# Six pairs turned by one write and one read each, first loads ahead of the first row, and a wait before TensorE's last branch

## The chip, the cores and the metric

The kernel runs on one NeuronCore of one Trainium2 chip. The metric is device time in microseconds, the median of several executions; smaller is better. Traces come from one profiled execution.

## The reference

One transformer layer on x of 16 sequences x 256 rows x 128 columns, all in float32, with layer norms without gain or bias around both halves:

```python
def ref(x, Wq, bq, Wk, bk, Wv, bv, w_gate, w_up, w_down):
    x = x + ln(attn(ln(x)))          # one head: softmax(Q K^T / sqrt(128)) V
    x = x + ln(ffn(ln(x)))
    return x
def ffn(x):                          # int32 weights, 384 hidden, scaled by 1/127
    return (silu(x @ wg.T) * (x @ wu.T)) @ wd.T
```

## The kernel before

Each engine has its own instruction list, and semaphores tie the lists together; the order on each engine is written out by hand.

**Attention phase.** It runs over the 16 sequences b (two tiles of 128 rows each), pipelined so that each step i on TensorE does scores of sequence i+1, transposes of the probabilities of i, projections of i+2 and the attention product of i (`step_a`, L1144). Sequences 0 to 4 are near: VectorE normalises their rows (`normalise1`, L786) and TensorE transposes them (`transpose_xn`, L1078). Sequences 5 to 15 are far: their transposed x is loaded from memory (`load_xT`, three loads), and only the row scales 1/sigma have to be brought across. For that VectorE takes statistics, GpSimd makes the powers (`far_power`, L436), and SyncE writes each group's scales to memory as a row and reads it back as a broadcast over all partitions (`spread_rstd`, L331: wait for the powers, write, wait for the write, read). VectorE then multiplies (`scale_xT`, L797, line L809). There are six such groups; the first has one sequence, the others two. The broadcast row is read by VectorE with a step of twice the number of sequences in its group.

SyncE issues in order: x in six loads with the biases between, xT load 0, spreads 0 and 1, xT load 1, the integer gate and up weights (`wguT_int`), spread 2, xT load 2, the down weights, spreads 3 to 5. All go through one DMA queue.

GpSimd casts the integer weights between its attention steps (`cast_ffn_weight`, L489, after steps 3, 5 and 7). In between it makes the powers that the attention norms and the residual `residual1` (L847, line L853) wait for.

**Feed-forward phase.** It runs over 8 pairs of sequences, m = 0 to 7 (512 rows, four tiles). VectorE normalises the pair (`normalise2`, L879); it has to be transposed before TensorE can use it. For pairs 0 to 2 (`m < TURNED`, TURNED = 3) TensorE transposes the four tiles (`transpose_xn2`, L1155, line L1164). For pairs 3 to 7 VectorE turns 32 x 32 blocks (`transpose_blocks`, L894, line L901), and SyncE moves the blocks into place through memory (`turn_blocks`, L358): four writes of 64 KB in 512-byte pieces, a wait for them, and one read of 256 KB in rows of 2 KB. ScalarE then makes a rounded high part (`xn2T_hi_out`, line L608), VectorE the rest as a low part (`xn2T_lo_out`, line L909), and TensorE multiplies both with the gate and up weights in three chunks (`gate_up`, line L1177). VectorE multiplies silu(gate) and up (`hidden_chunk`, line L919), TensorE makes the down product (`down`, line L1195), ScalarE its mean squares (line L637), GpSimd the power of the variance (line L483), and VectorE, partly ScalarE and GpSimd, the last residual (`residual2`, line L948), which SyncE stores.

On VectorE one step of this phase runs: hidden chunks 0 and 1 of pair m, low part of m+1, residual of m-2, hidden chunk 2 of m, then pair m+3 normalised and turned. On TensorE: gate and up chunks 0 and 1 of m, transposes of m+1 if it is not turned, half of the down product of m-1, chunk 2 of m, the other half.

**The seam.** Between the phases both are mixed (`seam` on ScalarE and VectorE, `seam_a` and `seam_b` on TensorE). VectorE normalises pairs 0, 1, 3 (and turns 3), then hidden chunks of pair 0 and the low part of pair 1, then normalises pair 2, then hidden chunks of pair 1 with the residuals of sequences 14 and 15 and the low part of pair 2, then pair 4. `gate_up(m, c)` waits for the hidden product two chunks before.

**The end.** The last pairs are stored in parts (`halves`, L280): pair 6 in two halves, pair 7 as a half and two single tiles, the last tile by ScalarE's own queue. The variance of pair 7's first part is made by VectorE (`last_variances`, L922) ahead of the last tile of pair 6.

TensorE's program holds the feed-forward phase twice, under a branch on a flag (L1238): with two passes where the weights are exact in their high part (as here), and with four passes else. At the end of the first body a branch jumps over the second.

Of the kernel before, what the change touches and what calls it, by code (L numbers as in the profile page):

```python
# [6 lines left out]
def sandwich_block(nc, x_in, xT_in, wqkv_in, bqkv_in, wguT_in, wdT_in, rstd_rows, xn2_rows, out):  # L7
# [11 lines left out]
    ALU = mybir.AluOpType  # L19
# [5 lines left out]
    P = 128  # L25
# [7 lines left out]
    Q = 32  # L33
    TURNED = 3
# [13 lines left out]
    with ctx:  # L48
# [160 lines left out]
        xn2_turned_ready = sem("xn2_turned_ready")  # L209
        blocks_ready = sem("blocks_ready")  # L210
# [110 lines left out]
        def _(sp):  # L321
# [25 lines left out]
            load_xT(0)  # L347
            spread_rstd(0)
            spread_rstd(1)
            load_xT(1)  # L350
            sp.dma_start(wguT_int[:], wguT_in).then_inc(wgu_loaded, 16)
            spread_rstd(2)
            load_xT(2)
            sp.dma_start(wdT_int[:], wdT_in).then_inc(wd_loaded, 16)
            for g in range(3, len(FAR_GROUPS)):
                spread_rstd(g)

            def turn_blocks(m, u):  # L358

                sp.wait_ge(blocks_ready, m - TURNED + 1)  # L360
                row = xn2_rows[m - TURNED]
                for b in range(P // Q):
                    sp.dma_start(row.rearrange("(c q) (b e) -> b q c e", q=Q, b=P // Q)[b],  # L363
                                 xn2_blocks[b * Q:(b + 1) * Q, u].rearrange("q c k e -> q c (k e)")).then_inc(blocks_stored, 16)
                sp.wait_ge(blocks_stored, (m - TURNED + 1) * 64)
                if m >= TURNED + 2:
                    sp.wait_ge(xn2T_ready, m - 1)
                sp.dma_start(xn2T_all[:, u], row).then_inc(xn2T_landed[u], 16)
# [18 lines left out]
            turn_blocks(TURNED, TURNED % 2)  # L387
            for m in range(NM):
                if m + TURNED + 1 < NM:
                    turn_blocks(m + TURNED + 1, (m + TURNED + 1) % 2)  # L390
                store(m, m % 2)
# [308 lines left out]
        def _(dve):  # L700
# [85 lines left out]
            def normalise1(b, u, tiles_of_step=range(J)):  # L786
# [4 lines left out]
                for j in tiles_of_step:  # L791
                    last = nc.vector.tensor_scalar(xn[:, u, j], x_sb[:, bass.ds(b * J + j, 1), :], mv1[:, u, j, 0:1],
                                                   rstd_all[:, u, LN1, j:j + 1], ALU.subtract, ALU.mult)
                if J - 1 in tiles_of_step:
                    last.then_inc(xn_ready, 1)
# [83 lines left out]
            def normalise2(m, u):  # L879
# [8 lines left out]
                for k in range(FK):  # L888
                    t = bass.ds(m * FK + k, 1)
                    last = nc.vector.tensor_scalar(xn2[:, m % 3, k:k + 1], x1_sb[:, t, :], neg_mean[:, t], rstd2[:, t],  # L890
                                                   ALU.add, ALU.mult)
                last.then_inc(xn2_ready if m < TURNED else xn2_turned_ready, 1)

            def transpose_blocks(m, u):  # L894
# [4 lines left out]
                if m >= TURNED + 2:  # L899
                    dve.wait_ge(blocks_stored, (m - 1 - TURNED) * 64)  # L900
# [32 lines left out]
            def residual2(m, u):  # L933
# [5 lines left out]
                for n, half in enumerate(halves(m)):  # L939
# [3 lines left out]
                    for k in half:  # L943
                        if k in added_tiles(m):
                            continue
                        if m == NM - 2 and k == FK - 1:
                            last_variances(NM - 1, 1 - u, (0,))
# [5 lines left out]
            def step_b(m, u):  # L953
                hidden_chunk(m, 0, u, (u * HC + 0) % 2)
# [4 lines left out]
                normalise2(m + 3, 1 - u)  # L959
                transpose_blocks(m + 3, 1 - u)  # L960
# [46 lines left out]
            def seam():  # L1007
# [14 lines left out]
                normalise2(3, 1)  # L1022
                transpose_blocks(3, 1)
# [4 lines left out]
                normalise2(2, 0)  # L1028
# [7 lines left out]
                normalise2(4, 0)  # L1036
                transpose_blocks(4, 0)
# [8 lines left out]
        def _(pe):  # L1046
# [31 lines left out]
            def transpose_xn(b, u):  # L1078
# [3 lines left out]
                pe.wait_ge(xn_ready, b + 1)  # L1082
                if b >= 1:
                    pe.wait_ge(xnT_ready, b)
                for j in range(J):
                    last = nc.tensor.transpose(bank_t[:, j * P:(j + 1) * P], xn[:, u, j], ident[:])
# [151 lines left out]
            with pe.If(lo_used == 0):  # L1238
                seam_b(exact_hi=True)
                run_phase_b(pe, partial(step_b, exact_hi=True))  # L1240
            with pe.Else():
# [33 lines left out]
```

## Time and profile before

| | |
|---|---|
| time, median of 3 runs | 116.86 us (116.27 to 117.06) |
| profiled execution: its own time | 115.46 us |
| its span, first to last instruction | 113.7 us |
| TensorE's granted clock | 0.999 |
| TensorE busy | 104.5 us, 92% of the span |
| VectorE busy | 89.4 us, 79% |
| ScalarE busy | 84.5 us, 74% |
| GpSimd busy | 57.3 us, 50% |
| DMA: bytes moved, mean rate | 10.67 MB, 94 GB/s |

The busy shares are means over stages that differ: what a change is worth is read in its own stage. PE is TensorE's matrix product and PEld its weight load, DVE VectorE, ACT ScalarE, POOL GpSimd, SP SyncE; a q behind a name is the engine's instruction sequencer, where DMA issues and branches stand. All times are in us from the start of the span, unless marked ns.

### The profile page before, as it was taken

What the parts mean: (1) busy time and instruction counts of PE and PEld (TensorE: products, weight loads), DVE (VectorE), ACT (ScalarE), POOL (GpSimd) and SP (SyncE); (2) the same over time, 40 slices, a digit from 0 to 9 for tenths busy, and PEclk for the clock granted to TensorE, in tenths of its full rate; (3) what the DMA queues carried; (4) which work ended last, traced back from release to release, by engine and by line L of the source; (5) the groups of instructions that cost most, each with busy time, mean ns of one, the idle gap of its engine ahead of it and who ended that gap; (6) DMA issues with size and microseconds to landing.
All of it is one profiled execution on the core that took longest, in us unless ns stands there. A gap on an engine that the chain in (4) does not pass through costs nothing.

```text
span 113.7 us, 2467 instructions
## 1 busy us (share of the span) xinstructions
PE 104.5 (92%) x691; PEld 93.2 (82%) x691; DVE 89.4 (79%) x287; ACT 84.5 (74%) x320; POOL 57.3 (50%) x125
## 2 busy tenths in 40 slices
PE   6979999996999999999999999999999999999900
PEld 6868799995788999999997768898989898989900
DVE  0798995738789899899989989989999964737360
ACT  5533787994889999898989999867676757586510
POOL 4373656360887869554336118852433323342860
PEclk9999999999999999999999999999999999999999
DMA  2897005487582320320000033033536342502241
GB/s 87 269 337 253 3 0 41 21 136 274 49 297 22 81 80 13 49 46 3 6 0 0 0 92 92 6 81 108 157 103 190 106 138 66 169 3 90 98 137 53
DMA packets 10846, 10.67 MB, mean 94 GB/s; under 512 B 1872, under 2 KB 9040, under 8 KB 10832
## 3 DMA queue, kind: packets, MB, share of 16 engines
q1 hardware_dynamic: 10544, 10.24, 34.1%
q10 hardware_dynamic: 288, 0.26, 0.7%
q8 instruction: 7, 0.11, 0.4%
q14 instruction: 7, 0.06, 0.2%
HBM read 7.08 MB, written 3.42 MB: 92 GB/s over the span
## 4 chain that ended last, share of the span: by engine, by line
PE 33%; DMA 23%; DVE 17%; ACT 7%; POOL 7%; issue 6%; SPq 4%; POOLq 0%; DVEq 0%; ACTq 0%
DMA rstd_rows<-rstd_far 7%; DMA rstd_bc<-rstd_rows 7%; PE bank_o L1140 6%; DVE xn L890 6%; DMA xn_rows<-xn_blocks 4%; SPq L363 4%; PE bank_k L1116 4%; PE bank_q L1097 3%; PE bank_v L1103 3%; PE bank_p L1129 3%; DVE xn_blocks L901 3%; DMA xn2T_all<-xn_rows 2%; PE bank_p L1195 2%; DMA x_sb<-in_L_attn_x 2%; POOL rs_y L483 2%
## 5 line engine op out<-in xcount | busy, mean ns | idle before, releaser
L465 POOL TENSOR_TENSOR rstd_all<-var_all,minus_half 128x4 f32<-128x4 f32 (+1 forms) x23 | 21.8, 949 | 6.8 <-ACT square_o L537 2.9
L1140 PE MATMUL bank_o<-cv,pT 128*128 128x129 f32 x128 | 17.9, 282 | 0.5 <-ACT pT L575 0.4
L1140 PEld LDWEIGHTS bank_o<-cv,pT 128*128 128x128 f32 x128 | 15.5, 191 | 1.5 <-ACT pT L575 1.5
L548 ACT ACTIVATE square_x<-x_sb,neg_mean 128x128 f32<-128x128 f32 x32 | 12.5, 401 | 0.0
L1195 PEld LDWEIGHTS bank_o<-wdT,hid 128*128 128x128 f32 x96 | 11.8, 191 | 0.6
L486 POOL TENSOR_TENSOR y_out<-y_out,x_sb 128x256 f32<-128x256 f32 x6 | 4.4, 729 | 15.5 <-ACT y_out L618 15.5
L1195 PE MATMUL bank_o<-wdT,hid 128*128 128x128 f32 x96 | 11.8, 275 | 0.0
L575 ACT ACTIVATE pT<-bank_p 128x512 f32<-128x512 f32 x16 | 9.6, 598 | 2.4 <-PE bank_p L1129 2.4
L1097 PE MATMUL bank_q<-xnT,wqk_bias 128*128 128x256 f32 x32 | 9.9, 390 | 1.2 <-DVE xnT L809 0.9
L1195 PEld LDWEIGHTS bank_p<-wdT,hid 128*128 128x128 f32 x84 | 10.4, 192 | 0.5
L919 DVE SCALAR_TENSOR_TENSOR hid<-silu_g,bank_k 128x512 f32<-128x512 f32 x12 | 8.2, 685 | 3.1 <-ACT silu_g L627 3.0
L1195 PE MATMUL bank_p<-wdT,hid 128*128 128x128 f32 x84 | 10.5, 275 | 0.0
L1103 PEld LDWEIGHTS bank_v<-wcv_bias,xnT 128*128 128x128 f32 x64 | 9.6, 191 | 1.1 <-DVE cv L844 0.3
L919 DVE SCALAR_TENSOR_TENSOR hid<-silu_g,bank_s 128x512 f32<-128x512 f32 x12 | 8.2, 684 | 2.6 <-ACT silu_g L627 2.5
L890 DVE TENSOR_SCALAR xn<-x_sb,neg_mean,rstd 128x128 f32<-128x128 f32 x32 | 10.2, 382 | 0.0
L853 DVE SCALAR_TENSOR_TENSOR x_sb<-bank_o,rstd_all,x_sb 128x128 f32<-128x128 f32 x32 | 9.6, 342 | 0.7 <-POOL rstd_all L465 0.7
L1103 PE MATMUL bank_v<-wcv_bias,xnT 128*128 128x129 f32 x64 | 9.8, 276 | 0.0
L1129 PE MATMUL bank_p<-ident,probs 128*128 128x128 f32 x64 | 9.7, 274 | 0.1
L483 POOL TENSOR_TENSOR rs_y<-ve_y,minus_half 128x4 f32<-128x4 f32 (+2 forms) x11 | 9.2, 845 | 1.2 <-DVE ve_y L930 0.5
L809 DVE TENSOR_TENSOR xnT<-xT_sb,rstd_bc 128x256 f32<-128x256 f32 x11 | 6.7, 612 | 3.8 <-DMA rstd_bc<-rstd_rows 2.7
L566 ACT ACTIVATE qwT<-bank_q,wqk_bias 128x256 f32<-128x256 f32 x16 | 7.6, 472 | 2.7 <-PE bank_q L1097 2.7
L1129 PEld LDWEIGHTS bank_p<-ident,probs 128*128 128x128 f32 x64 | 7.7, 141 | 2.1 <-ACT probs L585 0.7
(131 smaller groups left out, 273.2 us busy)
## 6 DMA issues: line engine op xcount, KB each, us to landing
x_sb<-in_L_attn_x SPq DMA_DIRECT2D x3, 512.0 KB, 6.2
out_x<-y_out SPq DMA_DIRECT2D x6, 256.0 KB, 2.6
rstd_bc<-rstd_rows SPq DMA_DIRECT2D x5, 256.0 KB, 4.2
xn_rows<-xn_blocks SPq DMA_DIRECT2D x20, 64.0 KB, 1.8
xn2T_all<-xn_rows SPq DMA_DIRECT2D x5, 256.0 KB, 2.7
xT_sb<-in_L_attn_xT SPq DMA_DIRECT2D x2, 512.0 KB, 5.5
xT_sb<-in_L_attn_xT SPq DMA_DIRECT2D x1, 384.0 KB, 7.5
wguT_int<-in_L_ffn_w_gate_upT SPq DMA_DIRECT2D x1, 384.0 KB, 6.3
```

The source lines that it names most:

```text
L465: nc.gpsimd.tensor_tensor(rstd, var, minus_half[:, 0:var.shape[1]], ALU.pow).then_inc(rstd_ready, 1)
L483: nc.gpsimd.tensor_tensor(rs_y[:, u, at], ve_y[:, u, at], minus_half[:, at], ALU.pow).then_inc(rs_y_ready, 1)
L548: last = nc.scalar.activation(square_x[:, u, j:j + 1], x1_sb[:, t, :], ACT.Square, bias=neg_mean[:, t], accum_out=ssq_x[:, u, j:j + 1])
L575: nc.scalar.activation(pT[:, u], bank_p[:].rearrange("p (t s) -> p t s", t=J), ACT.Copy).then_inc(pT_ready, 1)
L853: last = nc.vector.scalar_tensor_tensor(x1_sb[:, bass.ds(b * J + j, 1), :], bank_o[u][:, j * (D + 1):j * (D + 1) + D].unsqueeze(1), rstd_a ...
L890: last = nc.vector.tensor_scalar(xn2[:, m % 3, k:k + 1], x1_sb[:, t, :], neg_mean[:, t], rstd2[:, t], ALU.add, ALU.mult)
L919: nc.vector.scalar_tensor_tensor(hid[:, u, c], silu_g[:, par], W_SCALE * W_SCALE * XN2_SCALE, bank_u[par][:], ALU.mult, ALU.mult).then_inc ...
L1097: nc.tensor.matmul(bank_q[:, 0:S], wqk_bias[:, 0:D], xnT[:, u], start=True, stop=True).then_inc(qw_ps, 1)
L1103: last = nc.tensor.matmul(bank_v[:, j * (D + 1):(j + 1) * (D + 1)], xnT[:, u, j * P:(j + 1) * P], wcv_bias[:, 0], start=True, stop=True)
L1129: last = nc.tensor.transpose(bank_p[:, at:at + P], probs[:, u, j, t * P:(t + 1) * P], ident[:])
L1140: last = nc.tensor.matmul(bank_o[u][:, j * (D + 1):(j + 1) * (D + 1)], pT[:, u, t, j * P:(j + 1) * P], cv[:, u, t, 1:D + 2], start=(t == 0 ...
L1195: last = nc.tensor.matmul(y_tile(m, u, k), hid[:, u, c, k * P:(k + 1) * P], wdT[:, c], start=(c == 0), stop=(c == HC - 1))
```

## The change

- `TURNED` is 2: pair 2 is turned by VectorE and DMA as well, so six pairs are, and TensorE transposes pairs 0 and 1 only.
- A turned pair goes to memory in one write of 256 KB (each partition 2 KB, in one piece) and comes back in one read whose pieces are 512 bytes; before, the write was four DMAs of 512-byte pieces and the read had rows of 2 KB. For this the 128 columns come in another order (column q of block c at place 4q + c), which the gate and up weights, reordered on the host, follow. Pairs 0 and 1, which TensorE transposes, are brought into that order by the write of `normalise2`, so with a step of four floats; from pair 2 on the normalised tile stays contiguous.
- On VectorE the seam normalises and turns pair 2 where pair 3 stood, and pair 3 where pair 2 was only normalised. Pair 4 moves from the seam's end to the front of the next step, and each step's normalising and turning with it.
- SyncE issues xT load 1 and the gate and up weights right behind xT load 0, ahead of spreads 0 and 1; xT load 2 and the down weights come ahead of spread 2.
- TensorE transposes the first sequence's first tile once that tile is normalised (a new semaphore), and waits for the second only then.
- At the end, the variance of pair 7's first part is made one y_out earlier on VectorE.
- TensorE waits for the mean squares of pair 7's first part before it reaches the branch that jumps over the second body.

The diff's core (buffer sizes and wait counts that only follow TURNED are left out):

```diff
-    TURNED = 3
+    TURNED = 2
...
             load_xT(0)
+            load_xT(1)
+            sp.dma_start(wguT_int[:], wguT_in).then_inc(wgu_loaded, 16)
             spread_rstd(0)
             spread_rstd(1)
-            load_xT(1)
-            sp.dma_start(wguT_int[:], wguT_in).then_inc(wgu_loaded, 16)
-            spread_rstd(2)
             load_xT(2)
             sp.dma_start(wdT_int[:], wdT_in).then_inc(wd_loaded, 16)
-            for g in range(3, len(FAR_GROUPS)):
+            for g in range(2, len(FAR_GROUPS)):
                 spread_rstd(g)
...
-                row = xn2_rows[m - TURNED]
-                for b in range(P // Q):
-                    sp.dma_start(row.rearrange("(c q) (b e) -> b q c e", q=Q, b=P // Q)[b],
-                                 xn2_blocks[b * Q:(b + 1) * Q, u].rearrange("q c k e -> q c (k e)")).then_inc(blocks_stored, 16)
-                sp.wait_ge(blocks_stored, (m - TURNED + 1) * 64)
+                rows = xn2_rows[m - TURNED]
+                sp.dma_start(rows, xn2_blocks[:, u].rearrange("p c k e -> p (c k e)")).then_inc(blocks_stored, 16)
+                sp.wait_ge(blocks_stored, (m - TURNED + 1) * 16)
                 if m >= TURNED + 2:
                     sp.wait_ge(xn2T_ready, m - 1)
-                sp.dma_start(xn2T_all[:, u], row).then_inc(xn2T_landed[u], 16)
+                sp.dma_start(xn2T_all[:, u].rearrange("d (b f) -> d b f", b=P // Q),
+                             rows.rearrange("(b q) (c f) -> (q c) b f", b=P // Q, c=D // Q)).then_inc(xn2T_landed[u], 16)
...
-            turn_blocks(TURNED, TURNED % 2)
+            turn_blocks(2, 0)
+            turn_blocks(3, 1)
...
+                    if isinstance(b, int) and b == 0 and j == 0:
+                        last.then_inc(first_tile_ready, 1)
...
+                    if m < TURNED:
+                        to = to.rearrange("p (q c) -> p c q", q=Q)
+                    else:
+                        to = to.rearrange("p (c q) -> p c q", q=Q)
+                    last = nc.vector.tensor_scalar(to, x1_sb[:, t].rearrange("p (c q) -> p c q", q=Q), neg_mean[:, t:t + 1],
+                                                   rstd2[:, t:t + 1], ALU.add, ALU.mult)
...
-                        if m == NM - 2 and k == FK - 1:
+                        if m == NM - 2 and k == FK - 2:
                             last_variances(NM - 1, 1 - u, (0,))
...
             def step_b(m, u):
+                normalise2(m + 2, u)
+                transpose_blocks(m + 2, u)
                 hidden_chunk(m, 0, u, (u * HC + 0) % 2)
...
                 hidden_chunk(m, 2, u, (u * HC + 2) % 2)
-                normalise2(m + 3, 1 - u)
-                transpose_blocks(m + 3, 1 - u)
...
                 residual1(A_END - 2, 1)
-                normalise2(3, 1)
-                transpose_blocks(3, 1)
+                normalise2(2, 0)
+                transpose_blocks(2, 0)
...
                 hidden_chunk(0, 2, 0, 0)
-                normalise2(2, 0)
+                normalise2(3, 1)
+                transpose_blocks(3, 1)
...
                 hidden_chunk(1, 2, 1, 1)
-                normalise2(4, 0)
-                transpose_blocks(4, 0)
...
-                pe.wait_ge(xn_ready, b + 1)
                 if b >= 1:
+                    pe.wait_ge(xn_ready, b + 1)
                     pe.wait_ge(xnT_ready, b)
+                else:
+                    pe.wait_ge(first_tile_ready, 1)
                 for j in range(J):
+                    if b == 0 and j == 1:
+                        pe.wait_ge(xn_ready, 1)
...
                 run_phase_b(pe, partial(step_b, exact_hi=True))
+
+                pe.wait_ge(ms_y_ready, parts_before(NM - 1) + 1)
...
+    given["L0_ffn_w_gate_upT"] = gate_up.reshape(-1, 32, *gate_up.shape[1:]).swapaxes(0, 1).reshape(gate_up.shape)
```

## Rows read from the trace of the kernel before

**Rows 1.** busy us of each engine by stretch (instructions), then clock, DMA share, GB/s

```profile
38.30:57.20 18.90, 18.90 (x135) 17.62 (x134) 17.71 (x60) 17.79 (x73) 11.50 (x23) 1.00 0.14 31
72.57:99.87 27.30, 27.30 (x184) 24.70 (x182) 22.91 (x50) 18.51 (x68) 10.57 (x18) 1.00 0.40 117
```

**Rows 2.** TensorE in order of time: start, length, line, count, [idle before]

```profile
26.77 0.70 PE L1097 MATMUL bank_q<-xnT,wqk_bias 128*128 128x256 f32 x2 [0.91 <-DVE xnT L809]
...
28.68 1.03 PE L1116 MATMUL bank_k<-xnT,qwT 128*128 128x256 f32 x4
...
32.58 1.03 PE L1116 MATMUL bank_s<-xnT,qwT 128*128 128x256 f32 x4
...
36.12 1.03 PE L1116 MATMUL bank_k<-xnT,qwT 128*128 128x256 f32 x4
```

**Rows 3.** all engines in order of time, around GpSimd's first cast

```profile
28.38 0.50 POOL L493 CAST wguT_hi<-wguT_int 128x384 fp32r<-128x384 int32 x1 [3.40 <-DMA wguT_int<-in_L_ffn_w_gate_upT]
...
28.54 0.36 DVE L835 TENSOR_TENSOR exp_bias<-neg_max,cv 128x2 f32<-128x2 f32 x1
...
30.70 0.61 DVE L853 SCALAR_TENSOR_TENSOR x_sb<-bank_o,rstd_all,x_sb 128x128 f32<-128x128 f32 x2 [0.66 <-POOL rstd_all L465]
```

**Rows 4.** SyncE's issues in order of time, the first row spread

```profile
14.34 0.34 SPq L336 DMA_DIRECT2D rstd_rows<-rstd_far  x1
```

**Rows 5.** busy time by stretch, the end of the first loads

```profile
10.00:11.00 1.00, 0.88 (x6) 0.68 (x5) 1.00 (x6) 0.47 (x1) 0.00 (x0) 1.00 0.44 167
```

**Rows 6.** in order of time, TensorE's first two transposes

```profile
6.11 0.44 PE L1086 MATMUL bank_t<-ident,xn 128*128 128x128 f32 x2 [0.54 <-DVE xn L792]
```

**Rows 7.** all engines in order of time, the seam between the phases

```profile
63.83 0.71 DVE L901 STREAM_TRANSPOSE xn_blocks<-xn 128x512 f32<-128x512 f32 x1
...
65.30 0.19 PEld L1177 LDWEIGHTS bank_q<-xn2T_hi,wguT_hi 128*128 128x128 f32 x1 [0.32 <-DVE hid L919]
...
68.40 0.68 DVE L919 SCALAR_TENSOR_TENSOR hid<-silu_g,bank_s 128x512 f32<-128x512 f32 x1
...
68.55 0.66 PE L1164 MATMUL bank_t<-ident,xn 128*128 128x128 f32 x4
...
69.57 0.60 ACT L608 ACTIVATE xn2T_hi<-bank_t 128x512 fp32r<-128x512 f32 x1
...
70.30 0.48 PE L1177 MATMUL bank_v<-xn2T_hi,wguT_hi 128*128 128x512 f32 x1
...
72.57 0.48 PE L1177 MATMUL bank_q<-xn2T_hi,wguT_hi 128*128 128x512 f32 x1
```

**Rows 8.** page, part 6: DMA issues, KB each, median us to landing

```profile
out_x<-y_out SPq DMA_DIRECT2D x6, 256.0 KB, 2.6
rstd_bc<-rstd_rows SPq DMA_DIRECT2D x5, 256.0 KB, 4.2
...
xn2T_all<-xn_rows SPq DMA_DIRECT2D x5, 256.0 KB, 2.7
```

**Rows 9.** line L809 on its own: shortest, median, longest ns, first and last start

```profile
L809 DVE TENSOR_TENSOR xnT<-xT_sb,rstd_bc x11: 425/630/648, 21.1 to 54.0; 128x256 f32<-128x256 f32 x11
```

**Rows 10.** ScalarE, VectorE and GpSimd in order of time, the last pair

```profile
107.37 0.20 ACT L637 ACTIVATION_READ_ACCUMULATOR square_y<-bank_o 128x1 f32 x1
...
107.68 0.35 DVE L948 SCALAR_TENSOR_TENSOR y_out<-bank_o,rs_y,x_sb 128x128 f32<-128x128 f32 x1 [0.33 <-POOL rs_y L483]
...
108.19 1.73 POOL L483 TENSOR_TENSOR rs_y<-ve_y,minus_half 128x2 f32<-128x2 f32 x3 [0.54 <-DVE ve_y L930]
```

**Rows 11.** the branch; DMA queues, 110.8 to 112 us; busy time by stretch

```profile
L1238 PEldq COMPARE_BRANCH  x2: 88/2086/4083, 58.5 to 106.1; - x2
...
q8 instruction: 1, 0.02, 5.5%
...
111.60:111.80 0.20, 0.00 (x0) 0.00 (x0) 0.00 (x0) 0.00 (x0) 0.00 (x0) 1.00 0.00 0
...
112.40:112.60 0.20, 0.00 (x0) 0.00 (x0) 0.00 (x0) 0.00 (x0) 0.00 (x0) 1.00 0.05 13
```

More of the change, by code:

```diff
@@ L209, in sandwich_block @@
         xn2_turned_ready = sem("xn2_turned_ready")
+        first_tile_ready = sem("first_tile_ready")
         blocks_ready = sem("blocks_ready")
@@ L385, in store @@
                                      y_out[:, m % 3, part[0]]).then_inc(out_stored[m % 3], 16)
-            turn_blocks(TURNED, TURNED % 2)
+            turn_blocks(2, 0)
+            turn_blocks(3, 1)
             for m in range(NM):
-                if m + TURNED + 1 < NM:
-                    turn_blocks(m + TURNED + 1, (m + TURNED + 1) % 2)
+                if m + 4 < NM:
+                    turn_blocks(m + 4, m % 2)
                 store(m, m % 2)
@@ L888, in normalise2 @@
                 for k in range(FK):
-                    t = bass.ds(m * FK + k, 1)
-                    last = nc.vector.tensor_scalar(xn2[:, m % 3, k:k + 1], x1_sb[:, t, :], neg_mean[:, t], rstd2[:, t],
-                                                   ALU.add, ALU.mult)
+                    t = m * FK + k
+                    to = xn2[:, m % 3, k]
+                    if m < TURNED:
[4 more added lines that the diff above has]
+                                                   rstd2[:, t:t + 1], ALU.add, ALU.mult)
                 last.then_inc(xn2_ready if m < TURNED else xn2_turned_ready, 1)
@@ L899, in transpose_blocks @@
                 if m >= TURNED + 2:
-                    dve.wait_ge(blocks_stored, (m - 1 - TURNED) * 64)
+                    dve.wait_ge(blocks_stored, (m - 1 - TURNED) * 16)
                 nc.vector.transpose(xn2_blocks[:, u].rearrange("p c k e -> p k c e"),
@@ L1262 @@
     w_down = np.asarray(inputs["L0_ffn_w_down"])
-    given["L0_ffn_w_gate_upT"] = np.stack([np.asarray(inputs["L0_ffn_w_gate"]).T, np.asarray(inputs["L0_ffn_w_up"]).T], 1)
+    gate_up = np.stack([np.asarray(inputs["L0_ffn_w_gate"]).T, np.asarray(inputs["L0_ffn_w_up"]).T], 1)
+    given["L0_ffn_w_gate_upT"] = gate_up.reshape(-1, 32, *gate_up.shape[1:]).swapaxes(0, 1).reshape(gate_up.shape)
     given["L0_ffn_w_downT"] = w_down.T.reshape(-1, 128, w_down.shape[0]).transpose(1, 0, 2)
@@ L1270 @@
     args.append(nc.dram_tensor("rstd_rows", (6, 2 * shape[1]), mybir.dt.float32, kind="Internal").ap())
-    args.append(nc.dram_tensor("xn2_rows", (5, 128, 512), mybir.dt.float32, kind="Internal").ap())
+    args.append(nc.dram_tensor("xn2_rows", (6, 128, 512), mybir.dt.float32, kind="Internal").ap())
     args.append(nc.dram_tensor("out_x", shape, mybir.dt.float32, kind="ExternalOutput").ap())
```

## The prediction

> **What bounds the kernel now.** I read the busy time by stretch first, then the order of TensorE's instructions, then what the other engines did wherever TensorE stood still, and last the end of the program. In two stretches TensorE has no gap: 18.90 us of 18.90 in the middle of the attention phase and 27.30 of 27.30 in the feed-forward phase, with VectorE at 17.71 and 22.91 [rows 1]. Whatever only makes another engine or a transfer earlier there is worth nothing. The first stretch holds six attention steps, so a step costs 3.15 us; the second holds five pairs, 5.46 each.
>
> So time can be won in four places. First, the chain at the start. Second, the steps between 26 and 36 us: the score products start at 28.68, 32.58 and 36.12, that is 3.90 and 3.54 us apart where 3.15 is the floor, 0.75 + 0.39 = 1.14 lost, after a stall of 0.91 at 26.77 [rows 2]. Third, the seam between the phases. Fourth, the tail after the last product.
>
> **Loads in front of the first row.** Before the change GpSimd stands 3.40 us, until 28.38, waiting for wguT_int before it can cast it, and its queue behind the cast holds the powers for the attention norms. Under the cast a 2-element exp_bias took 0.36 us, and the next residual waited 0.66 for rstd_all [rows 3]. With wguT_int and the second xT load issued right behind the first xT load, no wait of SyncE lies between them and the start. The move passes two row spreads. The first spread issues at 14.34 [rows 4]; at 10 to 11 us the queue is already running dry (0.44 busy at 167 GB/s, so 380 at full share) [rows 5], and the 512 + 384 KB now added take 2.4 us by that rate, so they end near 13 us, 1.3 before the spread needs the queue. If they ran at half that rate, the spread and all four rows behind it would come 1 us late.
>
> What it gives: of the 0.36 us exp_bias I take 0.2 as the cast's share (an estimate); it releases the exponentials that the first slow step waited for. The residual comes 0.66 earlier, which covers nearly the whole 0.39 of the second slow step; I take 0.35. Sum 0.55, bounds 0 and 1.14. The stall of 0.91 at 26.77 I leave in: it comes from the second broadcast row, and behind that one a 512 KB xT load still follows, as before. The third spread is now queued behind 704 KB instead of 896; with TensorE the bound after 36 us that only makes it safer.
>
> **First tile.** TensorE's first two transposes wait 0.54 for both normalised tiles and take 0.44 [rows 6]; four take 0.66 [rows 7], so one more costs 0.11. The first can now run while VectorE makes the second tile. The chain goes on through this product to the first row, so I count 0.11 (0 to 0.2). The extra wait on TensorE stands in front of the second transpose only.
>
> **Pair 2 turned by VectorE and DMA.** TensorE loses four transposes at 68.55, 4 x 0.11 = 0.45. VectorE gets one more block transpose, 0.71 us [rows 7]. The order in the seam becomes: pair 2 normalised and turned where pair 3 was, and pair 3 normalised and turned where pair 2 was only normalised. Elsewhere VectorE's order does not change: what opens a feed-forward step now is what closed the step before. So the hidden product at 68.40 moves by 0.71 and some 0.12 for the transpose's own wait (an estimate), to 69.24, and ends 0.68 later at 69.92. The gate product at 70.30 needs it; without the transposes TensorE would be there at 69.85. It waits 0.1, and 0.35 of the 0.45 stays. Next to be late is the turned pair itself. Blocks are ready at 64.54; one write of 256 KB (out_x of that size: 2.6) and a read (2.7) [rows 8] end at 69.9, where ScalarE takes the pair at 69.57 now. With 0.60 for the high part and about 0.7 for the low one (a 512-column instruction of VectorE takes 0.68 here [rows 7]) it is ready near 71.5 if VectorE is free at once, and near 71.7 behind its queue; the first product of pair 2, at 72.57 before and now at 72.22, has 0.5 to spare. The read now goes in 512-byte pieces. Its price isn't in the trace: below it is the 2.7 of the same bytes, above it the 4.2 of the slow 256 KB row broadcast [rows 8], 1.5 more, 1.0 beyond the slack. I take 2.7 to 3.1, nearest to the read of the same buffer. Three DMA issues fewer per pair and a shorter turn for pairs 3 to 7 give nothing: TensorE has no gap there [rows 1].
>
> **The new layout of pairs 0 and 1.** Their normalised tiles are written with a step of four floats (16 bytes). No row shows such a write. The nearest is the far rows' scaling, VectorE over 256 columns: 425 ns at the shortest, which is the first (its group has one sequence, so the broadcast row is read in steps of two floats), and 630 in the median of eleven, where groups of two make it steps of four [rows 9]. That is 0.8 ns a column, 0.1 us for a 128-column tile, 0.4 for a pair. Bounds: 0 and 0.8. Both pairs stand in VectorE's queue ahead of its first hidden product, for which TensorE waits 0.32 at 65.30 [rows 7], so this lies on the path. The delays of the two pairs run in parallel (one through the exponentials, one on VectorE), so I count 0.42 once, as a loss. The Trainium skill, SBUF — State Buffer, section "Door 1: The DMA port swizzle (why `[64,N]` ≈ `[32,N]`)", says that SBUF has 16-byte lines and that each access which crosses to a new line pays. By that rule a write in steps of four floats pays on every column and the loss stands; the rows show only the read, and if writes were free the sum would be 2.3. The permuted weights cost nothing on the chip. From pair 2 on the tile is contiguous again.
>
> **The tail.** The last pair's first variances move ahead of one y_out (0.35) on VectorE; GpSimd stands idle 0.54 for them and then works through three powers in a row [rows 10]. I count 0.3 (0 to 0.54).
>
> The branch at the end of TensorE's code takes 4083 ns from 106.1, where the one not taken took 88. After it, between 110.8 and 112, TensorE's instruction queue brings one piece of 0.02 MB, right among the last stores: all but a few of their packets are through before 111.60, then nothing moves, and the rest trickles until 112.6 [rows 11]. That is one DMA engine late by 1.0 us, and the program waits for it. With the new wait the branch starts when the last pair's first squares are done, 107.57 [rows 10], 1.5 us later, and the piece comes after 112.3, when the stores are through. Gain 1.0; bounds 0 (it hits other stores that matter) and 1.3. Nothing is queued behind that wait but the branch and TensorE's end.
>
> **Sum.** 0.55 + 0.11 + 0.35 - 0.42 + 0.3 + 1.0 = 1.9 us. The profiled execution took 115.46 with a span of 113.7; it becomes 113.6, span 111.8. The median of the timed runs is 1.4 above it, and on that scale the forecast is 116.86 - 1.9 = 115.0.
>
> **The rivals.**
> - *The branch gives nothing.* The fetch is only moved onto other stores, or the branch isn't held at all. For it: the piece must come at some time, and the stores of the last three parts leave over two microseconds. Against: the last stores have no packets after 111.6. Then 0.9 is left, 116.0. Chance 0.17.
> - *The seam costs more.* The 512-byte read takes 4.2, so pair 2 is ready 1.0 after TensorE wants it, or the strided writes cost 0.8. For it: ScalarE has only 0.3 before it stands waiting. Against: the same bytes, no other traffic then. Sum 0.9 to 1.5, 115.4 to 116.0. Chance 0.13.
> - *The second row comes earlier too.* Then the 0.91 at 26.77 goes as well: 114.1, with the rest of the 1.14 113.5. Against: a load of the same size follows it as before. Chance 0.08.
> - *TensorE's late end becomes the program's end (slower than before).* Place: after the last branch. If TensorE cannot finish before that second piece has come, all of it moves 1.5 us and nothing of the tail counts: 1.5 - 0.55 - 0.11 + 0.07 = 0.9 slower, 117.8. It decides once TensorE's drain ends after the last store, 111.9 in the new span. For it: the branch alone lasts 4.1 us, so it ends near 111.7. Against: before, the second piece comes when the branch is already over. The Trainium skill, Runtime: NRT & Kernel Launch, section "Instruction fetch mechanics", says a taken branch out of the loaded pages fetches its target before execution goes on, and later blocks are fetched ahead while the current one runs. By that the second piece is a block fetched ahead, which nothing waits for. Chance 0.07.
> - *The loads reach into the first spread*: 1 us late on all rows, 116.0 to 118. Chance 0.03.
>
> **How the numbers follow.** The forecast itself has 0.52, 114.2 to 115.9. A measurement of this kernel tells about 1% from no change, so faster means under 115.7, slower over 118.0. Most of the forecast's chance and all of the third rival's, with a little of the first two, is faster: 0.60. Most of the first two, the rest of the forecast and half of the fourth are within 1%: 0.31. The other half of the fourth, the fifth, and the poor ends all at once (0 + 0 - 0.65 - 0.8 + 0 + 0 = -1.45, 118.3) are slower: 0.09. The range reaches to the first two rivals together, 1.9 - 1.0 - 1.0 = -0.1, that is 116.9, and to the good ends, 1.14 + 0.2 + 0.35 + 0 + 0.54 + 1.3 = 3.5, that is 113.4; the last two rivals are left out.
>
> **What would show it.** The cast without a wait near 25 us; score products 3.15 apart from 32 us on; one write of 256 KB and one read landing within 5.7 us of the blocks; tiles of pairs 0 and 1 at some 0.44 us each; no transposes of pair 2 and its gate product without a wait; the last stores without a gap of 0.4 us in their packets. Wrong it would be if the second row still ruled until 40 us, if TensorE waits for pair 2, or if the branch outlasts the stores.

## The result, and the profile after

The changed kernel takes 113.22 us (median of 4 runs, 112.95 to 113.31) beside 116.56 for the kernel before (4 runs, 115.51 to 117.06): ratio 0.972, 95% interval 0.965 to 0.979, 3.3 us faster. I had forecast 115.0, with 113.4 as the low end: right in sign, too small in size, and outside the range. On another chip the changed kernel stayed where it was, at 113.27, while the kernel before took 117.70; on two more chips the kernel before took 117.27 and 117.51. The medians here are over all executions, while the ratios and their intervals leave out the few slow ones, over 1.5% above the fastest of their kernel.

| | before | after |
|---|---|---|
| median of timed runs | 116.56 | 113.22 |
| profiled execution (span) | 115.46 (113.7) | 113.31 (111.5) |
| timed median above the profiled one | 1.1 to 1.4 | -0.1 |

The last line matters most. The two profiled executions differ by 2.15 us, near my sum of 1.9; the rest of the 3.3 is that the kernel before usually runs slower than the one execution that I read, and the changed kernel does not.

TensorE in order of time (start, length, line, [idle before]); line 1126 is the score product that was 1116, line 1107 the projection that was 1097:

```profile
24.54 1.03 PE L1126 MATMUL bank_s<-xnT,qwT 128*128 128x256 f32 x4
26.73 0.70 PE L1107 MATMUL bank_q<-xnT,wqk_bias 128*128 128x256 f32 x2 [0.73 <-DVE xnT L811]
28.64 1.03 PE L1126 MATMUL bank_k<-xnT,qwT 128*128 128x256 f32 x4
...
32.33 1.03 PE L1126 MATMUL bank_s<-xnT,qwT 128*128 128x256 f32 x4
35.48 1.03 PE L1126 MATMUL bank_k<-xnT,qwT 128*128 128x256 f32 x4
38.63 1.03 PE L1126 MATMUL bank_s<-xnT,qwT 128*128 128x256 f32 x4
```

The score products are 3.69 us apart after 28.64, where they were 3.90, and 3.15 after 32.33, where they were 3.54 [rows 2]. The stall at 26.7 is still there. All engines around GpSimd's first cast, the same view as [rows 3]:

```profile
25.36 0.51 POOL L493 CAST wguT_hi<-wguT_int 128x384 fp32r<-128x384 int32 x1
...
28.51 0.14 DVE L837 TENSOR_TENSOR exp_bias<-neg_max,cv 128x2 f32<-128x2 f32 x1
...
29.70 0.62 DVE L855 SCALAR_TENSOR_TENSOR x_sb<-bank_o,rstd_all,x_sb 128x128 f32<-128x128 f32 x2
```

The cast no longer waits 3.40 us for its load, the exp_bias takes 0.14 instead of 0.36, and the residual follows without its 0.66 of waiting. The start and the seam, in order of time (first tile, tiles of pair 0, one turn's write and read, the first gate product of pair 2):

```profile
6.10 0.59 PE L1096 MATMUL bank_t<-ident,xn 128*128 128x128 f32 x2 [0.19 <-DVE xn L792]
...
55.09 1.17 DVE L897 TENSOR_SCALAR xn<-x_sb,neg_mean,rstd 128x128 f32<-128x128 f32 x4
...
63.93 0.32 SPq L362 DMA_DIRECT2D xn_rows<-xn_blocks  x1
65.94 0.37 SPq L366 DMA_DIRECT2D xn2T_all<-xn_rows  x1
68.94 0.64 ACT L608 ACTIVATE xn2T_hi<-xn2T_all 128x512 fp32r<-128x512 f32 x1
69.23 0.50 PE L1187 MATMUL bank_v<-xn2T_hi,wguT_hi 128*128 128x512 f32 x1
71.52 0.48 PE L1187 MATMUL bank_q<-xn2T_hi,wguT_hi 128*128 128x512 f32 x1
```

The four strided tiles of pair 0 take 1.17 us together, 0.29 each. The gate product that stood at 70.30 [rows 7] is at 69.23 and waits for nothing; pair 2 begins at 71.52. The page's list of DMA issues (KB each, median us to landing) and the busy time by stretch:

```profile
xn_rows<-xn_blocks SPq DMA_DIRECT2D x6, 256.0 KB, 2.0
xn2T_all<-xn_rows SPq DMA_DIRECT2D x6, 256.0 KB, 2.8
...
rstd_bc<-rstd_rows SPq DMA_DIRECT2D x5, 256.0 KB, 3.8
```

```profile
71.52:98.82 27.30, 27.30 (x183) 24.71 (x182) 23.95 (x51) 19.83 (x74) 11.31 (x20) 1.00 0.38 127
110.20:110.70 0.50, 0.00 (x0) 0.00 (x0) 0.00 (x0) 0.00 (x0) 0.00 (x0) 1.00 0.88 240
110.70:111.00 0.30, 0.00 (x0) 0.00 (x0) 0.00 (x0) 0.00 (x0) 0.00 (x0) 1.00 0.00 0
```

The read in 512-byte pieces takes 2.8 us (2.7 before), and the feed-forward pairs still take 5.46 us each with TensorE never idle. The tail, and the branch:

```profile
106.66 0.17 DVE L937 TENSOR_SCALAR ve_y<-ms_y 128x2 f32<-128x2 f32 x1 [0.33 <-POOL rs_y L483]
...
106.91 1.73 POOL L483 TENSOR_TENSOR rs_y<-ve_y,minus_half 128x2 f32<-128x2 f32 x3 [0.28 <-DVE ve_y L937]
...
108.68 0.35 DVE L955 SCALAR_TENSOR_TENSOR y_out<-bank_k,rs_y,x_sb 128x128 f32<-128x128 f32 x1
109.06 0.35 ACTq L695 DMA_DIRECT2D out_x<-y_out  x1
109.29 0.43 SPq L383 DMA_DIRECT2D out_x<-y_out  x1
```

```profile
L1248 PEldq COMPARE_BRANCH  x2: 88/1940/3791, 57.9 to 106.6; - x2
```

The stores run at full rate until 110.7 and leave no packet behind: from the last store's issue to the end of the span it is 111.5 - 109.29 = 2.2 us, where it was 113.7 - 110.34 = 3.4. The last store of the kernel before:

```profile
110.34 0.35 ACTq L695 DMA_DIRECT2D out_x<-y_out  x1
```

Where the 2.15 us between the two profiled executions come from, along the chain: the first load landed 0.25 later by chance (-0.25), the first tile 0.11, the steps between 24 and 36 us 0.78, the seam 0.42, the variances 0.25, then -0.22 because SyncE is still issuing another store when the last one is ready (0.87 us at 108.38; the last experiment shows why), and the end of the stores 1.15. Sum 2.24; the 0.09 over is the rounding of the spans.

### The profile page after: what moved, and what is told of

It reads as the page before. It is cut to its first block, busy times and chain, and to the rows that moved or that the text cites. A ratio compares the mean times of both kernels' runs of the same rounds, so it can differ in the third digit from the quotient of the medians.

```text
span 111.5 us, 2448 instructions
## 1 busy us (share of the span) xinstructions
PE 104.4 (94%) x687; PEld 93.5 (84%) x687; DVE 89.2 (80%) x288; ACT 84.5 (76%) x320; POOL 57.2 (51%) x125
## 4 chain that ended last, share of the span: by engine, by line
PE 60%; DMA 13%; DVE 10%; POOL 5%; ACT 4%; issue 3%; SPq 1%; POOLq 0%
PE bank_p L1205 8%; PE bank_o L1205 7%; PE bank_o L1150 7%; DMA rstd_rows<-rstd_far 6%; PE bank_q L1187 5%; PE bank_k L1187 5%; PE bank_v L1187 4%; PE bank_s L1187 4%; DMA rstd_bc<-rstd_rows 4%; PE bank_k L1126 4%; PE bank_q L1107 4%; PE bank_v L1113 4%; DMA x_sb<-in_L_attn_x 3%; PE bank_p L1139 3%; PE bank_s L1126 3%
## 5 line engine op out<-in xcount | busy, mean ns | idle before, releaser
L627 ACT ACTIVATE silu_g<-bank_q 128x512 f32<-128x512 f32 x12 | 7.3, 607 | 2.8 <-PE bank_q L1187 2.7
L434 POOL TENSOR_TENSOR var_all<-ssq_x,d_eps_col 128x2 f32<-128x2 f32 x16 | 3.4, 209 | 11.7 <-ACT square_x L548 11.6
```

## The experiments

A row here is one group's scales on their way through memory: the second serves sequences 6 and 7, the third 8 and 9, the fourth 10 and 11. Four theories, A to C from the two traces and D after the first four runs. A: each edit is worth on the timed median what it shows in the two profiled executions. B: the kernel before loses more in most timed runs than in its profiled one because the piece of TensorE's code hits the stores harder. C and D: it loses more because the loads make the far rows late by an amount that changes from execution to execution; D says which, the loads issued behind the second and the third row.

**One edit alone, on the kernel before.** The loads in front:

```diff
             load_xT(0)
+            load_xT(1)
+            sp.dma_start(wguT_int[:], wguT_in).then_inc(wgu_loaded, 16)
             spread_rstd(0)
             spread_rstd(1)
-            load_xT(1)
-            sp.dma_start(wguT_int[:], wguT_in).then_inc(wgu_loaded, 16)
-            spread_rstd(2)
             load_xT(2)
             sp.dma_start(wdT_int[:], wdT_in).then_inc(wd_loaded, 16)
-            for g in range(3, len(FAR_GROUPS)):
+            for g in range(2, len(FAR_GROUPS)):
```

> The kernel before, with the loads of wguT_int and the second xT in front of the first row spread, and nothing else. Theory A (each edit is worth on the timed median what it shows in the profiled execution): score products 0.64 earlier from 36 us on, so 0.6 us faster, ratio 0.995. Theory C (the 1.4 us by which the timed runs of before lie above its profiled one come from this stretch, where a load now and then lands late): 1.5 to 2 us faster, ratio 0.985, and a spread of the runs as small as that of the changed kernel (0.4 us).

Measured: 116.38 us beside 117.27, ratio 0.989 (0.982 to 0.997). Its steps are those of the changed kernel, 4.11, 3.70 and then 3.15 us. The gain of 0.9 (medians) to 1.2 us (ratio) lies between A and C, and the runs spread more than the 0.4 us of the changed kernel.

Only the wait in front of the branch:

```diff
                 run_phase_b(pe, partial(step_b, exact_hi=True))
+                pe.wait_ge(ms_y_ready, parts_before(NM - 1) + 1)
```

> The kernel before, with only the wait in front of TensorE's last branch. Theory A: the stores are no longer late, 0.85 to 1.0 us faster, ratio 0.992. Theory B (the 1.4 us come from the piece of TensorE's code, which hits the last stores harder in most timed runs than in the profiled one): 1.8 to 2.4 us faster, ratio 0.982, and the runs lie within 0.5 us of each other. Rival (TensorE's late end becomes the program's end): no gain or slower.

Measured: 116.06 us beside 117.27, ratio 0.988 (0.982 to 0.995), with a spread of 1.3 us that theory B does not allow. From the last store's issue to the end of the span it is 2.2 us. The surprise is in the attention phase of this run, where the old order of the loads stands. VectorE's scaling of the far tiles (line 809) and TensorE:

```profile
26.30 0.62 DVE L809 TENSOR_TENSOR xnT<-xT_sb,rstd_bc 128x256 f32<-128x256 f32 x1 [2.04 <-DMA rstd_bc<-rstd_rows]
29.03 0.61 DVE L809 TENSOR_TENSOR xnT<-xT_sb,rstd_bc 128x256 f32<-128x256 f32 x1
33.79 0.62 DVE L809 TENSOR_TENSOR xnT<-xT_sb,rstd_bc 128x256 f32<-128x256 f32 x1 [1.16 <-issue]
...
41.07 0.62 DVE L809 TENSOR_TENSOR xnT<-xT_sb,rstd_bc 128x256 f32<-128x256 f32 x1 [1.88 <-DMA rstd_bc<-rstd_rows]
...
34.46 0.70 PE L1097 MATMUL bank_q<-xnT,wqk_bias 128*128 128x256 f32 x2 [0.20 <-DVE xnT L809]
...
41.74 0.70 PE L1097 MATMUL bank_q<-xnT,wqk_bias 128*128 128x256 f32 x2 [0.20 <-DVE xnT L809]
```

The first tile of the third row is scaled at 33.79, in the execution that I predicted from at 32.89, and TensorE's steps stay at 3.58 and 3.70 us by turns until 47 us instead of falling to 3.15 after 36. The profile names no releaser for the wait of 1.16 us, but the row's broadcast landed at 33.71, just ahead of the scaling. That is what led to theory D. The fourth row is late here as well: scaled at 41.07 where the first profile has 38.84, with TensorE waiting for it at 41.74. Its write was issued at 32.48 and landed at 35.72, behind the loads, which landed at 35.51; its broadcast then took 5.3 us with no load behind it, where the other four executions with the old order took 3.8 to 4.2. Why it did is not shown.

Only the new turn, with the new layout of pairs 0 and 1:

> The kernel before, with only the new turn: pair 2 turned by VectorE and the queues, one write and one read per pair, pairs 0 and 1 in the new layout with the weights permuted. By my prediction's terms 0.35 - 0.42 = 0.07 slower. Theory A: the strided writes cost 0.06 per pair and the first product of pair 2 comes 0.4 earlier, so 0.4 us faster, ratio 0.9965.

Measured: 116.44 us beside 117.27, ratio 0.994 (0.991 to 0.997): faster, by more than the interval though by under 1%. From the last score product to the first gate product of pair 2 it is 13.54 us, in the kernel before 72.57 - 58.62 = 13.95. My 0.07 slower is wrong.

**The changed kernel without the wait in front of the branch** (the line of the second experiment taken out again):

> The changed kernel without the wait in front of TensorE's last branch. Theory A: 0.85 to 1.0 us slower than the changed kernel, near 114.1. Theory B: 1.8 to 2.4 slower, 115 to 115.6, with a spread of over 1 us between runs. If nothing but the end of TensorE's code were moved and the stores waited for something else: 113.2 as before.

Measured: 114.73 us (114.39 to 115.25), 1.5 above the changed kernel as timed on two other chips, between A and B. Its branch (duration least, median, most), and busy time by stretch at the end (DMA share and GB/s last):

```profile
L1248 PEldq COMPARE_BRANCH  x2: 88/2086/4083, 57.8 to 105.0; - x2
```

```profile
109.75:110.25 0.50, 0.00 (x0) 0.00 (x0) 0.00 (x0) 0.00 (x0) 0.00 (x0) 1.00 0.84 234
110.25:110.75 0.50, 0.00 (x0) 0.00 (x0) 0.00 (x0) 0.00 (x0) 0.00 (x0) 1.00 0.00 0
110.75:111.25 0.50, 0.00 (x0) 0.00 (x0) 0.00 (x0) 0.00 (x0) 0.00 (x0) 0.87 0.07 11
111.25:111.50 0.25, 0.00 (x0) 0.00 (x0) 0.00 (x0) 0.00 (x0) 0.00 (x0) 0.50 0.04 10
```

The pattern of [rows 11] is back: the stores' packets stop before 110.25, half a microsecond of nothing, and then a trickle until 111.4. Across all runs but the last, from the issue of the last store to the end of the span:

| the wait ahead of the branch | last issue to end, us |
|---|---|
| absent (before, loads alone, turn alone, changed without it, before again) | 3.4, 3.5, 4.0, 3.5, 3.8 |
| present (changed, changed again, loads behind, third load later, variances late, contiguous tiles, branch alone, first tile undone) | 2.2, 2.2, 2.3, 2.3, 2.2, 2.3, 2.2, 2.2 |

So the wait is worth 3.6 - 2.2 = 1.4 us on average; the profiled execution of before, at 3.4, was the shortest of its kind. Where the wait is present, the second piece of code begins 0.3 to 0.5 us after the stores' last packet; where it is absent, it begins 1.6 to 2.2 us before it.

**The loads, from the other side.** The changed kernel again, as the measure on the chip of the next three runs:

> The changed kernel, without an edit, on the same chip as the next three: the measure for them. From the first comparison and from the run without the branch wait (1.2 to 1.5 above it): 113.2 to 113.6 us, steps of 4.1 and 3.7 us and then 3.15 in the attention phase.

Measured: 113.27 us (113.12 to 113.55), before on this chip 117.70, ratio 0.965 (0.961 to 0.969). Then with the loads behind the row spreads as before (the first diff backwards):

> The changed kernel with its loads back behind the row spreads. Theory D (the loads behind the second and the third row are what makes the time of before vary; with them every execution loses another amount between 24 and 48 us): 1.0 to 1.4 us slower than the changed kernel on the median, the runs spread over more than 1.2 us, and the steps after the fifth sum to at least 0.7 us more above the floor of 3.15 than the 1.5 of the new order. Theory A (only the 0.64 us of the two profiled executions): 0.6 slower with a spread of 0.4.

Measured: 114.89 us (114.56 to 115.70): 1.6 slower, no run of one within the runs of the other. That is more than either theory said; the spread of 1.1 us is just under D's 1.2 and far from A's 0.4. Its third row:

```profile
33.92 0.64 DVE L812 TENSOR_TENSOR xnT<-xT_sb,rstd_bc 128x256 f32<-128x256 f32 x1 [0.96 <-issue]
```

**The kernel before again**, unedited:

> The kernel before, without an edit: a second look at its trace. Theory D (the loads behind the second and the third row make its time vary between executions): the third row's first scaling starts between 32.9 (as profiled first) and 33.9 us (as in the three other executions with the old order), the steps of the attention phase above the floor of 3.15 sum to 2.3 to 4.0 us after the fifth, and what the run has over the first profiled one (115.46) is that difference. If the time varied elsewhere (start, end), these steps would sum to 2.3 again.

Measured: 116.51 us, third row scaled at 33.50. For all executions, the start of the third row's first scaling, and the time of the eight steps from the sixth score product to the fourteenth (25.2 at the floor of 3.15):

| order of the loads | third row first scaled, us | eight steps, us |
|---|---|---|
| old: before as first profiled | 32.89 | 27.46 |
| old: branch alone, turn alone, before again, loads behind | 33.79, 33.80, 33.50, 33.92 | 29.15, 28.09, 27.93, 28.33 |
| new: changed, loads alone, changed without the branch wait | 31.74, 32.01, 32.24 | 26.68, 26.70, 26.68 |
| new: changed again, variances late, contiguous tiles, branch later | 31.89, 32.01, 31.72, 32.19 | 27.05, 26.84, 26.81, 27.07 |

The execution I predicted from is the best of five with the old order, by 0.5 to 1.7 us. The means are 28.19 and 26.83: the loads are worth 1.36 us, and theory D holds in the main. Not in all: before again took 1.05 us more than the first profile, and these steps hold only 0.47 of it; most of the rest lies behind the last store (3.8 against 3.4), so theory B has a part too. Before again lost its extra half microsecond at the second row (a step of 4.71 us where the first profile had 4.28), turn alone and loads behind at the second and the third, branch alone nearly all at the third and the fourth. Two things go with the earlier third row. Its broadcast is issued at 28.04 to 28.46 in the seven executions of the new order above and at 28.51 to 29.05 in the five of the old, where its 2 KB write stands behind 896 KB instead of 704; and no load runs beside the broadcast, which takes 3.5 to 4.2 us from issue to first scaling (31.74 - 28.04 in the changed kernel) where it took 4.4 to 5.1 (32.89 - 28.51, 33.79 - 28.73).

**The third load later still:**

```diff
             spread_rstd(0)
             spread_rstd(1)
+            spread_rstd(2)
             load_xT(2)
             sp.dma_start(wdT_int[:], wdT_in).then_inc(wd_loaded, 16)
-            for g in range(2, len(FAR_GROUPS)):
+            for g in range(3, len(FAR_GROUPS)):
```

> The changed kernel with the third xT load and wdT_int behind the third row instead of the second, where the kernel before has them. If a load behind a row is what makes that row late (theory D): the second row's broadcast takes some 2.7 us instead of 4.4, TensorE's stall of 0.7 us at 26.7 is gone, the steps of 4.1 and 3.7 become 3.15 to 3.4, and the third row is late instead, by less than TensorE needs or not: 0.5 to 1.5 us faster than the changed kernel if it holds, 0 to 0.7 slower if the third row then rules. If the second row's lateness has another cause (its own 2 KB write of 2 us, the first row ahead of it): 4.1 and 3.7 stay and the time with them.

Measured: 112.63 us (112.51 to 112.88), 0.64 faster than the changed kernel on the same chip, every run below its lowest; against before 0.960 (0.955 to 0.964). It beats both kernels.

```profile
25.47 0.81 DVE L812 TENSOR_TENSOR xnT<-xT_sb,rstd_bc 128x256 f32<-128x256 f32 x1 [1.36 <-DMA rstd_bc<-rstd_rows]
28.16 0.62 DVE L812 TENSOR_TENSOR xnT<-xT_sb,rstd_bc 128x256 f32<-128x256 f32 x1
30.97 0.62 DVE L812 TENSOR_TENSOR xnT<-xT_sb,rstd_bc 128x256 f32<-128x256 f32 x1
...
26.33 0.70 PE L1108 MATMUL bank_q<-xnT,wqk_bias 128*128 128x256 f32 x2 [0.36 <-DVE xnT L812]
```

The second row comes 0.6 to 0.9 us earlier (25.47 against 26.06 and 26.33), TensorE's stall falls to 0.36, and the third row is in time although the load now follows it: its write, with no load ahead, landed 2.1 us after its issue (23.53 to 25.62; 4.4 in the changed kernel), its broadcast in 4.3. But the second row's broadcast still takes 25.47 - 21.52 = 3.95 us, not 2.7, and the steps of 3.72 and 3.70 us remain: the load behind was only a part of that row's lateness.

**The last pair's variances undone** (the condition back at the last tile):

> The changed kernel with the last pair's first variances again behind the last y_out of the pair before. By my term 0.3 slower (0 to 0.54); by the two profiles 0.25: the powers start 0.54 instead of 0.28 us after the one before them, and the last store is issued 0.25 to 0.3 later.

Measured: 113.29 us beside 113.27 on the same chip. In its trace the powers wait 0.54 again and the last y_out starts at 109.22 instead of 108.93, the span is 111.8 instead of 111.5: 0.3. The median does not show it, with runs that spread over 0.8 us. Whether the edit is worth 0.3 or nothing on the timed runs stays open.

**The first tile undone** (both tiles waited for again):

> The changed kernel with TensorE's first two transposes waiting for both normalised tiles again. By my term 0.11 slower (0 to 0.2): from the start of the first tile's normalisation to xnT 1.14 us as before instead of 1.03. On the median 113.3 to 113.5, not to be told from 113.27; the trace decides.

Measured: 113.50 us, too near to 113.27 on another chip to tell, and in its profiled execution TensorE's first products already took longer (two at 5.28 took 0.77 us, 0.55 in the changed kernel), so its trace says nothing of 0.1 us. The other traces do: from the first tile's normalisation to xnT it is 1.14, 1.12, 1.13, 1.13, 1.14 us in the five executions with the old wait and 1.02 or 1.03 in all eight others with the new one.

**Contiguous tiles:**

```diff
-                    if m < TURNED:
-                        to = to.rearrange("p (q c) -> p c q", q=Q)
-                    else:
-                        to = to.rearrange("p (c q) -> p c q", q=Q)
+                    to = to.rearrange("p (c q) -> p c q", q=Q)
```

> The changed kernel with the normalised tiles of pairs 0 and 1 written contiguous instead of in steps of four floats, the weights left permuted (so these two pairs multiply in the wrong order; the work is the same). By my term 0.42 us faster than the changed kernel, near 112.85, with tiles of 0.28 us; by the trace of the changed kernel (1.17 us for four tiles against 1.11) no difference: 113.2 to 113.4, and the first gate product of pair 2 13.5 us after the last score product as before.

Measured: 113.41 us (113.08 to 113.76), not faster than the changed kernel on the other chips. VectorE's tiles of pair 0:

```profile
55.18 1.11 DVE L894 TENSOR_SCALAR xn<-x_sb,neg_mean,rstd 128x128 f32<-128x128 f32 x4
```

From the last score product to pair 2 it is 71.60 - 58.07 = 13.53 us, to the hundredth what it is with strided tiles (71.52 - 57.99). The layout costs 0.06 us per pair on VectorE and nothing on the path.

**The branch held longer:**

```diff
-                pe.wait_ge(ms_y_ready, parts_before(NM - 1) + 1)
+                pe.wait_ge(ms_y_ready, parts_before(NM - 1) + 3)
```

> The changed kernel with TensorE's last branch held until the last part's squares instead of the first's, some 0.8 to 1.1 us later. My rival of TensorE's late end: the branch lasts 3.8 us, so TensorE ends near 111.4 instead of 110.4, behind the last store's landing (111.1), and the program is 0.3 to 0.8 us slower than the changed kernel. If nothing waits for TensorE's end, or the stores alone set it: 113.2 to 113.4.

Measured: 113.93 us (113.58 to 114.45), 0.7 above the changed kernel on the other chips, with the branch 1.1 to 1.4 us later.

```profile
L1248 PEldq COMPARE_BRANCH  x2: 88/1800/3511, 58.2 to 108.0; - x2
```

```profile
109.05 1.28 SPq L383 DMA_DIRECT2D out_x<-y_out  x1
109.36 0.35 ACTq L695 DMA_DIRECT2D out_x<-y_out  x1
```

The branch ends at 108.0 + 3.5 = 111.5 and the span at 112.0; in the changed kernel it ends at 106.6 + 3.8 = 110.4, before the last store lands. That looks like the rival of TensorE's late end, but the traces say otherwise. The last store, ScalarE's, landed at 111.57, still after the branch, and the span ended 0.43 us later; in all fourteen profiled executions it ends 0.43 to 0.44 us after the last store has landed. What made the stores late is the branch's first piece of code, which came from 108.93 to 109.95. SyncE's issue of its last store began inside it and took 1.28 us instead of 0.43, to 110.33. In every one of the fourteen executions a store that SyncE began to issue during that piece was done 0.36 to 0.39 us after the piece's end; in the changed kernel it was SyncE's store before its last (0.87 us at 108.38, piece from 107.70 to 108.87). So, by this one trace, holding the branch this long costs time because its first piece then meets the last store's issue; TensorE's end itself was only 0.1 us ahead of the last landing.

## Why the prediction was too small, step by step

**What bounds the kernel.** Right: the middle stretches kept 3.15 and 5.46 us, and all of the gain came from the four places named. The second row's stall stayed, as forecast, at 0.73 us where it was 0.91.

**Loads in front.** Right in mechanism, wrong in size. The cast without a wait, the shorter exp_bias and the residual without its wait all came, and in the two profiled executions the steps gained 0.78 us where I had 0.55. Over all traces it is 1.36 and on the medians 1.6 when they are moved back, above my upper bound of 1.14; made alone on the kernel before, they gave 0.9 to 1.2. The step that failed is the sentence on the third spread: "with TensorE the bound after 36 us that only makes it safer". TensorE is the bound right after 36 us only where the third row happens to come early; in three of the four other executions with the old order the steps stayed at 3.5 to 3.7 us behind it, in one of them, where the fourth row was late too, until 47 us. The bound of 1.14 was the loss of one execution, not of the kernel.

**First tile.** 0.11 forecast, 0.11 measured.

**Pair 2's turn.** 0.35 forecast. The turn came in time: written in 2.0 us, read in 2.8, high part started at 68.94 where I had allowed 69.9. My 71.5 for the pair's low part was 0.3 above its own terms (69.9 + 0.60 + 0.7 = 71.2), and changed nothing. The gate product no longer waits, and 0.42 of the 0.45 stays.

**The strided tiles.** This term, 0.42 lost, was wrong: 0.29 us for a tile instead of 0.44, and nothing on the path (0.42 kept with strided and with contiguous tiles). I had taken the price of a write from an instruction that reads with a step and has two tensor operands. The Trainium skill, SBUF — State Buffer, section "Door 1: The DMA port swizzle (why `[64,N]` ≈ `[32,N]`)", counts an access that crosses to a new 16-byte line as dearer. The trace has this write dearer by 5% only, 1.17 against 1.11 us for four tiles, and the measurement decides. Why the far rows' scaling takes 630 ns instead of 425 was not tried.

**The tail.** Variances: 0.3 forecast, 0.25 to 0.3 in the traces, not seen on the median. The branch: 1.0 forecast, 1.15 in the two profiled executions, 1.4 over all traces; mechanism right, again undersized because the one execution of before had the shortest end of its kind. The Trainium skill, Runtime: NRT & Kernel Launch, section "Instruction fetch mechanics", has later blocks fetched ahead while the current one runs. The trace agrees: in the changed kernel the second piece comes from 111.03 to 112.20, after the stores' last packet at 110.72, and the span ends at 111.5 without waiting for it.

**The sum and its scale.** On the scale of the profiled execution I forecast 113.6, and it took 113.31. That nearness is in part luck: the 0.42 for strided tiles did not come, and the later start and SyncE's held issue, 0.47 that I had not counted, stood in for it. The second failed step is the move to the median: "The median of the timed runs is 1.4 above it, and on that scale the forecast is 116.86 - 1.9". This carried the 1.4 us over as something the change leaves alone. By the traces most of it is what the change removes: of what the profiled execution of before was better by than the mean of its kind, 28.19 - 27.46 = 0.73 lies in the eight steps and 3.64 - 3.36 = 0.28 behind the last store, 1.0 in all. The timed runs themselves have no traces, so this is worked out and not seen. With the measured terms the sum is 1.36 + 0.11 + 0.42 + 0.28 + 1.4 = 3.6 us, between the 3.3 of the first comparison and the 4.1 of the ratio 0.965. It is 1.7 more than my 1.9: 0.8 from the loads, 0.4 from the strided tiles, 0.4 from the branch and 0.1 from the seam. The three edits timed alone make 0.989 x 0.988 x 0.994 = 0.972, the ratio of the whole.

**The rivals.** The branch did pay, the seam cost nothing, the second row did not come earlier (it does when the third load is moved as well, for 0.64 us, less than the 0.91 I had for it), the loads did not reach into the first spread, though they landed at 13.80, 0.7 us ahead of it where I had 1.3. TensorE's late end did not come either: held 1.1 to 1.4 us longer, the branch cost 0.7 us, and in the trace by way of the stores.

## What to carry to other kernels

When the timed runs lie well above the profiled execution, or scatter more than 1%, that gap may itself be a loss with a place, as most of it was here: forecast what the change does to it, and don't carry it over as a constant. In this kernel loads queued around the small transfers that the compute waits for made these late by an amount that varied; try such loads ahead of the first of them, or behind the last that is urgent. Price an access pattern from an instruction with the same operands and direction, or give the bounds zero as their likeliest end.

## What was not expected of the hardware

- The third row's broadcast, 256 KB from one row, took 3.5 to 4.2 us from issue to first use in the seven executions of the new order, where no load follows it on its queue, and 4.4 to 5.1 in the five with 704 KB right behind it, though it was issued first. A load behind is not the only cause: the fourth row's, with none, took 5.3 us in one execution.
- The branch's code fetch costs the end of the program 1.1 to 1.8 us when its second piece meets the stores, and leaves them alone when it comes 0.3 us after them. Its first piece holds a store that SyncE is just issuing until 0.36 to 0.39 us after the piece's end.
- A write in steps of four floats costs VectorE 5% (1.17 us against 1.11).
- A late row can cost more than its own lateness: with the third row at 33.8 to 33.9 us, TensorE took at least one more step of 3.5 to 3.7 us before it fell back to 3.15 than with that row at 32.9 to 33.5.
